# Projections first and value tasks spread over the first pairs, the splits of x moved from the experts stage into the attention loop

## The chip, the cores and the metric

The kernel runs on one core of one Trainium2 chip. The metric is the device time of one execution in microseconds; the kernel before took 1114.61 us, the median of three runs (1113.82 to 1114.85).

## What is computed

A layer that adds attention and a mixture of experts on the same normalised input. x is 8 batches of 512 tokens with 128 features; attention has 16 heads of 64, the experts are 8 with 512 hidden features, of which each token uses 2.

```python
xn = layernorm(x)
# attention, per batch and head; s = HD**-0.5 * adaptive_scale[head]
Q, K, V = xn @ Wq.T + bq, xn @ Wk.T + bk, xn @ Wv.T + bv
attn = softmax(s * Q @ K.T) @ V
a = layernorm(xn + attn @ Wo.T + bo) * gamma + beta
# experts: top 2 of 8 by softmax(xn @ gw.T + gate_b)
e = sum over the two chosen i of (silu(xn @ W1[i].T + b1[i]) @ W2[i].T + b2[i])
out = x + a + e
```

## The kernel before

Three stages follow each other, each a block in which the five engines run programs of their own and meet by semaphores.

**prepare** (to about 84 us) normalises x, keeps its transpose in `yacc` (128 features by 4096 tokens), normalises the weights and sorts the tokens into 72 blocks of 128 by expert.

**experts** (to about 255 us) runs over the 72 blocks. GpSimd's program is `gather(pool, b)` for each block, an indirect DMA of 128 rows, which waits until TensorE has transposed block b - 4. TensorE transposes the gathered block (L486), multiplies by the first weights (L494) and by the second ones (L502). VectorE copies the weights of the coming block into a ring (L546). From block 12 on, behind every second gather, GpSimd's program calls `casts(pool, n)`: each splits one fp32 tensor into two fp32r parts, a high one by a cast (L565) and a low one by a subtraction (L567). n 0 to 7 are the q and k weights, 8 to 15 the value weights, 16 to 23 the x of batches 0 to 7 (from `yacc` to `xs`).

**attention** (from 255 us) runs over 64 pairs p, a pair being two heads of one batch, 8 pairs a batch. `engine_program` calls for each engine a function of p and a half h (0 or 1), from p = -2, so that each pair's projections come two pairs ahead and its maxima one pair ahead. In `pe_half`, half 0 and half 1 each do: a maxima group of pair p + 1 (`pe_maxima`, L730, 4 in a pair), a scores group (`pe_scores`, L720 and L724), another scores group, another maxima group, and two groups of weights times values of the halves before (`pe_values_in`, L741). Behind them half 0 projects q and k of pair p + 2 (`project`, L700 to L702) and, from p = 4 on in even pairs, multiplies by Wo (L807); half 1 transposes the maxima of pair p + 1 (L814) and computes the value task p + 8 (`values`, L708 to L710: three matmuls of 512 columns). A value task i is one 128-token chunk by 512 value columns; batch b needs tasks 8b to 8b + 3 for its pairs 0 to 3 and 8b + 4 to 8b + 7 for its pairs 4 to 7. VectorE reduces each maxima group (L916) and makes the low parts of q and k (L927); ScalarE takes the exponentials (L854) and copies projections (L885, L887), shift (L891) and values (L895) out of PSUM. GpSimd adds exponentials (L1012, three additions a pair), gathers the experts' rows (L1028), and multiplies outputs by reciprocals that a DMA has spread over the partitions (L1038), with some additions of the finished batch between.

PSUM is full: `st_ps` has 4 banks, of which the scores groups take 0 and 1 or 2 and 3 in turn; the q projection and the value tasks use bank 2, the Wo product and the shift bank 3.

Ahead of the loop, TensorE does the value tasks 0 to 7 in banks 2 and 3 in turn, ScalarE copies each out (L1123), and only then `engine_program` begins with the projections of pair 0:

```python
for i in range(8):
    below(pe, v_ready, i - 1)
    values(st_ps[:, 2 + i % 2], i).then_inc(v_mm, 1)
pe.wait_ge(v_ready, 8)
```

Of the kernel before, what the change touches and what calls it, by code (L numbers as in the profile page):

```python
# [17 lines left out]
ALU = mybir.AluOpType  # L18
# [8 lines left out]
NPAIR = H // 2  # L27
# [421 lines left out]
def experts(nc, t):  # L449
# [3 lines left out]
    with ExitStack() as ctx:  # L453
# [128 lines left out]
        with nc.Block() as block:  # L582
# [35 lines left out]
            @block.gpsimd  # L618
            def _(pool):
                for b in range(4):  # L620
                    gather(pool, b)
                for b in range(4, BLOCKS):
                    gather(pool, b)
                    if b >= 12 and b % 2 == 0 and (b - 12) // 2 < 3 * NPAIR:
                        casts(pool, (b - 12) // 2)


def attention(nc, a, t, out):


    with ExitStack() as ctx:
# [28 lines left out]

        consts_set, consts_ready = sem("consts_set"), sem("consts_ready")
        q_mm, k_mm, v_mm, wo_mm = sem("q_mm"), sem("k_mm"), sem("v_mm"), sem("wo_mm")
# [41 lines left out]
        def values(out, i):  # L704
            b, half, c = i // 8, i // 4 % 2, i % 4
            xh, xl = (x[:, c * P:c * P + P] for x in x_parts(b))
            wh, wl = (t.wv[:, part, half * N:half * N + N] for part in range(2))
            nc.tensor.matmul(out, xh, wh, start=True, stop=False)  # L708
            nc.tensor.matmul(out, xh, wl, start=False, stop=False)
            return nc.tensor.matmul(out, xl, wh, start=False, stop=True)  # L710

        def v_to(i):
            return v_sb[:, i // 4 % 3, i % 4]

        def pe_scores(pe, p, s):
# [17 lines left out]
        def pe_values_in(pe, i):  # L733
            p, kc = i // 4, i % 4
            pe.wait_ge(exp_done, i + 1)
            if kc == 0:
                below(pe, o_copied, p)
                pe.wait_ge(v_ready, p // 4 * 4 + 4)
            for head, rows in HEADS:
                c0 = p % 4 * P + head * HD  # L740
                last = nc.tensor.matmul(o_ps[rows], v_sb[:, p // 4 % 3, kc, c0:c0 + HD], e_sb[:, i % 4, head],  # L741
                                        start=kc == 0, stop=kc == 3)
            last.then_inc(pv_done, 1)

        def pe_half(pe, p, h):
            s, i = 2 * h, 4 * p + 2 * h

            if pair_ok(p + 1):
                if h == 0:
                    pe.wait_ge(q_high, p + 2)  # L750
                    pe.wait_ge(k_high, p + 2)
                pe_maxima(pe, p + 1, s)
            if pair_ok(p):
                if h == 0:
                    pe.wait_ge(q_low, p + 1)
                    pe.wait_ge(k_low, p + 1)
                below(pe, exp_done, i - 1)
                if h == 1:
                    below(pe, y_copied, (p - 3) // NPAIR)
                pe_scores(pe, p, s)  # L760
                below(pe, exp_done, i)
                if h == 0:
                    pe.wait_ge(v_ready, min(p + 8, PAIRS))
                else:
                    pe.wait_ge(q_low, min(p + 3, PAIRS))
                    below(pe, y_added, (p - 2) // 2)
                pe_scores(pe, p, s + 1)
            if pair_ok(p + 1):
                pe_maxima(pe, p + 1, s + 1)

            for done in (i - 2, i - 1):
# [31 lines left out]
            if h == 0 and p % 2 == 0 and pair_ok(p - 4):  # L803
                pe.wait_ge(o_ready, p - 2)
                pe.wait_ge(exp_done, min(i + 2, 4 * PAIRS))
                for n in range(2):
                    last = nc.tensor.matmul(wo_ps, t.wo[:, (p - 4 + n) % NPAIR], o_sb[:, (p - 4 + n) % 4], start=n == 0, stop=n == 1)  # L807
                last.then_inc(wo_mm, 1)
            if h == 1 and pair_ok(p + 1):
                below(pe, exp_done, i + 2)  # L810
                below(pe, y_added, (p - 2) // 2)
# [3 lines left out]
                last.then_inc(shift_mm, 1)  # L815
            if h == 1 and pair_ok(p) and pair_ok(p + NPAIR):
                values(v_ps, p + NPAIR).then_inc(v_mm, 1)

# [37 lines left out]
        def act_normalise(act, b, c):  # L856
            act.wait_ge(offset_done, b + 1)
            below(act, stored, (b - 1) * 16)
            return nc.scalar.activation(out_sb[:, b % 2, c], y_tok[:, c], ACT.Identity, bias=offset[:, c:c + 1], scale=rstd[:, c:c + 1])

        def act_half(act, p, h):
            j = (p + 2) % NPAIR
            if pair_ok(p):
                act_exp(act, 4 * p + 2 * h)
                act_exp(act, 4 * p + 2 * h + 1)
            if h == 0 and pair_ok(p - 1):
                act.wait_ge(pv_done, 4 * p)
# [20 lines left out]
            if h == 1 and pair_ok(p + 1):  # L888
                act.wait_ge(shift_mm, p + 2)
                below(act, st_done, 4 * p)  # L890
                nc.scalar.activation(shift[:, (p + 1) % 2], shift_ps, ACT.Copy).then_inc(shift_ready, 1)  # L891
            if h == 1 and pair_ok(p) and pair_ok(p + NPAIR):
                act.wait_ge(v_mm, p + 9)
                below(act, pv_done, p // 4 * 16)
# [130 lines left out]
        def pool_half(pool, p, h):  # L1025
# [13 lines left out]
            if h == 1 and pair_ok(p):  # L1039
# [3 lines left out]
                if p % 2 == 1:  # L1043
                    for got in picked_up:
# [3 lines left out]
                        .then_inc(rows_added, 1)  # L1048

            b = finishing(p, 0)  # L1050
            if h == 0 and b is not None:
# [20 lines left out]
        with nc.Block() as block:  # L1072
# [36 lines left out]
            def _(pe):  # L1109
                for i in range(8):  # L1110
                    below(pe, v_ready, i - 1)
                    values(st_ps[:, 2 + i % 2], i).then_inc(v_mm, 1)
                pe.wait_ge(v_ready, 8)
                pe.wait_ge(consts_ready, 1)
                pe.wait_ge(consts_set, 6)
                engine_program(pe, pe_half)
# [3 lines left out]
            def _(act):  # L1120
                for i in range(8):
                    act.wait_ge(v_mm, i + 1)
                    nc.scalar.activation(v_to(i), st_ps[:, 2 + i % 2], ACT.Copy).then_inc(v_ready, 1)  # L1123
                engine_program(act, act_half)
# [83 lines left out]
```

## Time and profile before

| | |
|---|---|
| time, median of 3 | 1114.61 us (1113.82 to 1114.85) |
| the profiled execution | 1113.91 us |
| its span | 1112.0 us |
| TensorE busy | 1034.1 us, 93% |
| GpSimd busy | 791.4 us, 71% |
| VectorE busy | 673.1 us, 61% |
| ScalarE busy | 630.7 us, 57% |
| mean granted TensorE clock | 0.984 of full |

Times in the profile are microseconds from the start of the span. PE is TensorE's matmuls, PEld its weight loads (which run beside matmuls), DVE VectorE, ACT ScalarE, POOL GpSimd, SP the engine that issues most DMAs. L with a number is a line of the kernel. In a timeline a row with "x2" merges neighbouring instructions, and square brackets hold the idle time of the engine ahead of it and what ended that. The ends of matmuls are modelled; their starts are what to go by.

### The profile page before, as it was taken

To read this page: it belongs to the slowest core of one execution; us is meant where nothing else is said; L and a number is where in the kernel's file an instruction comes from. 1 tells how busy PE (TensorE), PEld (TensorE's weight loads), DVE (VectorE), ACT (ScalarE), POOL (GpSimd) and SP (SyncE) were. 2 spreads that over 40 slices of the span, in tenths; PEclk is the share of its full clock that TensorE was granted. 3 is DMA by queue.
4 is the path that set the end of the run, shared out by engine and by line. 5 is a ranking of instruction groups with operands and counts; after the bars stand their busy time and mean duration, and the time that the engine had idled before them with its cause. 6 is when DMAs were issued, how large, how long until landed. Compare 5 with 4: busy or idle time off the path is not lost. (4 is left out here: it accounts for less than half of the span.)

```text
span 1112.0 us, 18199 instructions
## 1 busy us (share of the span) xinstructions
PE 1034.1 (93%) x6387; PEld 635.4 (57%) x6387; DVE 673.1 (61%) x871; ACT 630.7 (57%) x1141; POOL 791.4 (71%) x535
## 2 busy tenths in 40 slices
PE   4636899896999999999999999999999999999997
PEld 4536899794555555555555555555555555555554
DVE  7493355343566666666656656666666666656665
ACT  3734666563655556555665565556556555655562
POOL 0364688850677777777788777877887787688875
PEclk9968999998999999999999999999999999999999
DMA  7701122121011111112111111111111112111111
GB/s 228 190 1 37 53 68 66 49 65 36 6 25 24 24 25 27 27 32 50 27 25 43 25 25 24 45 25 24 25 43 27 27 32 51 27 25 43 25 24 43
DMA packets 56596, 46.95 MB, mean 42 GB/s; under 512 B 10992, under 2 KB 45120, under 8 KB 56512
## 3 DMA queue, kind: packets, MB, share of 16 engines
q1 hardware_dynamic: 52160, 36.91, 12.9%
q0 software_dynamic: 4352, 8.92, 3.2%
q8 instruction: 53, 0.87, 0.3%
q14 instruction: 31, 0.25, 0.1%
HBM read 20.64 MB, written 8.91 MB: 27 GB/s over the span
## 5 line engine op out<-in xcount | busy, mean ns | idle before, releaser
L916 DVE TENSOR_REDUCE nmax<-m_ps 128x2 f32<-128x1024 f32 x256 | 311.2, 1216 | 98.1 <-PE m_ps L730 97.3
L854 ACT ACTIVATE e_sb<-st_ps 128x1024 f32<-128x1024 f32 x256 | 248.8, 1023 | 132.1 <-PE st_ps L724 129.0
L1012 POOL TENSOR_TENSOR e_sum<-e_sum,e_sb 128x1024 f32<-128x1024 f32 x126 | 299.9, 2380 | 25.9 <-ACT e_sb L854 16.1
L741 PE MATMUL o_ps<-e_sb,v_sb 128*64 128x512 f32 x1024 | 247.9, 605 | 0.0
L1012 POOL TENSOR_TENSOR e_sum<-e_sb 128x1024 f32<-128x1024 f32 x63 | 150.6, 2390 | 46.0 <-ACT e_sb L854 45.2
L1038 POOL TENSOR_TENSOR o_sb<-o_sb,r_rows 128x512 f32<-128x512 f32 x62 | 78.2, 1283 | 121.2 <-DMA r_rows<-r_inv 121.2
L922 DVE RECIPROCAL r_inv<-g_ps 128x256 f32<-128x256 f32 x62 | 108.5, 1751 | 51.5 <-PE g_ps L778 51.5
L741 PEld LDWEIGHTS o_ps<-e_sb,v_sb 128*64 128x64 f32 x1024 | 62.2, 136 | 113.9 <-issue 74.3
L927 DVE SCALAR_TENSOR_TENSOR q_lo<-st_ps,bias_all,q_hi 128x512 fp32r<-128x512 f32 x64 | 48.0, 751 | 128.9 <-ACT q_hi L885 128.9
L730 PE MATMUL m_ps<-k_hi,q_hi 64*128 64x512 f32 x512 | 115.9, 448 | 3.7 <-DVE nmax L916 2.7
L551 POOL DMA_INDIRECT exp_x_blk<-xn_rows,slot_token x72 | 81.6, 1134 | 37.3 <-PE exp_x_ps L486 22.5
L891 ACT ACTIVATE shift<-st_ps 128x512 fp32r<-128x512 f32 x64 | 38.2, 597 | 121.5 <-PE st_ps L814 121.5
L523 ACT ACTIVATE exp_hT<-exp_h_ps,exp_w_ring 128x128 f32<-128x128 f32 x288 | 82.4, 371 | 36.9 <-PE exp_h_ps L494 36.7
L720 PE MATMUL st_ps<-q_hi,k_hi 64*128 64x512 f32 x512 | 101.3, 392 | 0.0
L720 PE MATMUL st_ps<-q_hi,k_lo 64*128 64x512 f32 x512 | 100.9, 390 | 0.0
L720 PE MATMUL st_ps<-q_lo,k_hi 64*128 64x512 f32 x512 | 100.8, 390 | 0.0
L724 PE MATMUL st_ps<-shift,heads_one 64*128 64x512 f32 x512 | 100.8, 389 | 0.0
L730 PEld LDWEIGHTS m_ps<-k_hi,q_hi 64*128 64x128 f32 x512 | 48.1, 184 | 73.5 <-issue 57.0
L502 PE MATMUL exp_y_ps<-exp_w_ring,exp_hT 128*128 128x128 f32 x576 | 77.9, 279 | 6.6 <-ACT exp_hT L523 6.6
L494 PE MATMUL exp_h_ps<-exp_xT,exp_w_ring 128*128 128x128 f32 x576 | 77.9, 279 | 0.0
L869 ACT ACTIVATE o_sb<-o_ps 128x512 f32<-128x512 f32 x63 | 37.7, 599 | 68.1 <-PE o_ps L741 68.1
L542 DVE TENSOR_TENSOR exp_y_blk<-exp_y_ps,exp_w_ring 128x128 f32<-128x128 f32 x72 | 21.0, 291 | 91.2 <-PE exp_y_ps L502 91.2
(214 smaller groups left out, 1661.2 us busy)
## 6 DMA issues: line engine op xcount, KB each, us to landing
r_rows<-r_inv SPq DMA_DIRECT2D x248, 64.0 KB, 2.0
y_rows<-exp_y_blk SPq DMA_DIRECT2D x36, 128.0 KB
pre_w_in<-in_w_v SPq DMA_DIRECT2D x16, 256.0 KB, 5.0
pre_xn<-in_x SPq DMA_DIRECT2D x4, 512.0 KB, 5.9
xn_rows<-pre_xn SPq DMA_DIRECT2D x4, 512.0 KB, 7.2
x_in<-in_x SPq DMA_DIRECT2D x8, 256.0 KB, 3.1
out<-out_sb SPq DMA_DIRECT2D x7, 256.0 KB, 2.6
exp_x_blk<-xn_rows,slot_token POOLq DMA_INDIRECT x72, 2.9
```

The lines of the kernel that those rows point to most:

```text
L494: last = nc.tensor.matmul(h_ps[:, b % 2, c * P:c * P + P], w_ring[:, b % RING, c * P:c * P + P], xT[:, b % 2], start=True, stop=True)
L523: last = nc.scalar.activation(hT[:, b % 2, c], h_ps[:, b % 2, c * P:c * P + P], ACT.Silu, bias=w_ring[:, b % RING, B1_AT + c:B1_AT + c + 1])
L551: pool.indirect_dma_start(x_blk[:, b % 4], None, t.xn_rows, bass.IndirectOffsetOnAxis(ap=t.slot_token[:, b:b + 1], axis=0))\
L720: nc.tensor.matmul(st_ps[:, bank + head], k[rows, b3, kc], q[rows, b3], start=n == 0, stop=False)
L724: last = nc.tensor.matmul(st_ps[:, bank + head], heads_one[rows], shift[rows, p % 2], start=False, stop=True)
L730: last = nc.tensor.matmul(m_ps[:, head], q_hi[rows, p % 3, qt * P:qt * P + P], k_hi[rows, p % 3], start=True, stop=True)
L741: last = nc.tensor.matmul(o_ps[rows], v_sb[:, p // 4 % 3, kc, c0:c0 + HD], e_sb[:, i % 4, head], start=kc == 0, stop=kc == 3)
L854: nc.scalar.activation(e_sb[:, i % 4], st_ps[:, s % 2 * 2:s % 2 * 2 + 2], ACT.Exp).then_inc(exp_done, 1)
L916: nc.vector.tensor_reduce(nmax[:, p % 2, qt, 0:P:HD], m_ps[:], axis=AX.X, op=ALU.max, negate=True).then_inc(max_done, 1)
L922: nc.vector.reciprocal(r_inv[:, cols], g_ps[:, cols]).then_inc(r_done, 1)
L1012: nc.gpsimd.tensor_tensor(e_sum[:, p % 4], first, e_sb[:, i % 4], ALU.add).then_inc(e_added, 1)
L1038: nc.gpsimd.tensor_tensor(o, o, r_rows[:, n], ALU.mult).then_inc(o_ready, 1)
```

## The change

1. In the experts stage GpSimd splits x of batches 0 and 1 only; `casts` runs for n up to 17.
2. The splits of batches 2 to 7 are in `pool_half`: the cast for batch b = p // 8 + 2 in half 0 of the pairs with p % 8 = 1, the subtraction in half 0 of those with p % 8 = 4. TensorE waits for them (`x_split`) ahead of the first value task of each batch.
3. The loop of eight value tasks ahead of the attention loop is gone. The projections of pair 0 come first. Value tasks 0 to 3 follow one each behind the four maxima groups of pair 0, in banks 0 and 1; ScalarE copies them out in `act_half` at p = -1.
4. Value tasks 4 to 7 stand at the end of half 0 of pairs 0 to 3, in bank 3, each with a copy by ScalarE. `v_count` gives the place of a task in the new order of completion.

```diff
@@ experts, GpSimd
-                    if b >= 12 and b % 2 == 0 and (b - 12) // 2 < 3 * NPAIR:
+                    if b >= 12 and b % 2 == 0 and (b - 12) // 2 < 2 * NPAIR + 2:
                         casts(pool, (b - 12) // 2)
@@ attention
+        def v_count(i):
+
+            return i + 1 if i < 4 or i >= 8 and i > 11 else 2 * i - 3 if i < 8 else 2 * i - 10
...
-                pe.wait_ge(v_ready, p // 4 * 4 + 4)
+                pe.wait_ge(v_ready, v_count(p // 4 * 4 + 3))
...
+        def pe_first_values(pe, i):
+            below(pe, v_ready, i - 1)
+            values(st_ps[:, i % 2], i).then_inc(v_mm, 1)
+
@@ pe_half
                 pe_maxima(pe, p + 1, s)
+                if p == -1:
+                    pe_first_values(pe, s)
...
                 below(pe, exp_done, i - 1)
+                if i == 0:
+                    pe.wait_ge(v_ready, 4)
...
                 if h == 0:
-                    pe.wait_ge(v_ready, min(p + 8, PAIRS))
+                    pe.wait_ge(v_ready, v_count(min(p + 7, PAIRS - 1)) if p > 0 else 4)
                 else:
+                    if p < 4:
+                        pe.wait_ge(v_ready, v_count(p + 4))
                     pe.wait_ge(q_low, min(p + 3, PAIRS))
...
                 pe_maxima(pe, p + 1, s + 1)
+                if p == -1:
+                    pe_first_values(pe, s + 1)
...
+            if h == 0 and 0 <= p < 4:
+                pe.wait_ge(exp_done, i + 2)
+                values(wo_ps, p + 4).then_inc(v_mm, 1)
             if h == 1 and pair_ok(p + 1):
+                if p == -1:
+                    pe.wait_ge(consts_ready, 1)
+                    pe.wait_ge(consts_set, 6)
...
             if h == 1 and pair_ok(p) and pair_ok(p + NPAIR):
+                if p % NPAIR == 0 and p > 0:
+                    pe.wait_ge(x_split, p // NPAIR * 2)
                 values(v_ps, p + NPAIR).then_inc(v_mm, 1)
@@ act_half
+        def act_first_values(act, i):
+            act.wait_ge(v_mm, i + 1)
+            nc.scalar.activation(v_to(i), st_ps[:, i % 2], ACT.Copy).then_inc(v_ready, 1)
...
+            if p == -1:
+                act_first_values(act, 2 * h)
+                act_first_values(act, 2 * h + 1)
...
+            if h == 0 and 0 <= p < 4:
+                act.wait_ge(v_mm, v_count(p + 4))
+                nc.scalar.activation(v_to(p + 4), wo_ps, ACT.Copy).then_inc(v_ready, 1)
@@ pool_half
+            b = p // NPAIR + 2
+            if h == 0 and 0 <= p and b < B and p % NPAIR in (1, 4):
+                xh, xl = x_parts(b)
+                if p % NPAIR == 1:
+                    nc.gpsimd.tensor_copy(xh, t.yacc[:, b * N:b * N + N]).then_inc(x_split, 1)
+                else:
+                    pool.wait_ge(x_split, 2 * b - 3)
+                    nc.gpsimd.tensor_tensor(xl, t.yacc[:, b * N:b * N + N], xh, ALU.subtract).then_inc(x_split, 1)
@@ the programs of TensorE and ScalarE
-                for i in range(8):
-                    below(pe, v_ready, i - 1)
-                    values(st_ps[:, 2 + i % 2], i).then_inc(v_mm, 1)
-                pe.wait_ge(v_ready, 8)
-                pe.wait_ge(consts_ready, 1)
-                pe.wait_ge(consts_set, 6)
                 engine_program(pe, pe_half)
...
-                for i in range(8):
-                    act.wait_ge(v_mm, i + 1)
-                    nc.scalar.activation(v_to(i), st_ps[:, 2 + i % 2], ACT.Copy).then_inc(v_ready, 1)
                 engine_program(act, act_half)
```

## Rows read from the trace of the kernel before

**Rows 1.** Busy time by stage, the later part of the experts stage (window, length, engines).

```profile
core 0: us, PE busy (x) PEld busy (x) DVE busy (x) ACT busy (x) POOL busy (x), PEclk, DMA share, GB/s
196.00:226.00 30.00, 23.99 (x205) 22.85 (x204) 11.85 (x24) 16.27 (x61) 26.22 (x25) 1.00 0.19 54
```

**Rows 2.** Timeline of TensorE: start, length, instruction; transposes of gathered blocks, experts stage.

```profile
196.24 0.27 PE L486 MATMUL exp_x_ps<-ident,exp_x_blk 128*128 128x128 f32 x1
199.28 0.33 PE L486 MATMUL exp_x_ps<-ident,exp_x_blk 128*128 128x128 f32 x1 [0.98 <-DMA exp_x_blk<-xn_rows,slot_token]
...
226.36 0.27 PE L486 MATMUL exp_x_ps<-ident,exp_x_blk 128*128 128x128 f32 x1
...
247.22 0.27 PE L486 MATMUL exp_x_ps<-ident,exp_x_blk 128*128 128x128 f32 x1
```

**Rows 3.** Timeline of GpSimd, two blocks of the experts stage with one split.

```profile
201.35 1.18 POOL L551 DMA_INDIRECT exp_x_blk<-xn_rows,slot_token  x1 [0.15 <-issue]
...
203.77 1.09 POOL L565 CAST xs<-yacc 128x512 fp32r<-128x512 f32 x1
204.95 1.27 POOL L567 TENSOR_TENSOR xs<-yacc,xs 128x512 fp32r<-128x512 f32 x1
206.36 1.12 POOL L551 DMA_INDIRECT exp_x_blk<-xn_rows,slot_token  x1 [0.15 <-issue]
```

**Rows 4.** Timeline of all engines, the start of the attention stage.

```profile
255.24 0.47 PE L708 MATMUL st_ps<-wv,xs 128*128 128x512 f32 x1 [2.68 <-PEq L582]
...
256.97 0.23 DVE L1130 CAST heads_one<-heads_f 128x128 fp32r<-128x128 f32 x1 [4.08 <-POOL heads_f L1143]
...
262.52 0.50 PE L700 MATMUL st_ps<-xs,wqk 128*128 128x512 f32 x1 [0.69 <-ACT v_sb L1123]
...
264.93 0.75 DVE L927 SCALAR_TENSOR_TENSOR k_lo<-g_ps,bias_all,k_hi 128x512 fp32r<-128x512 f32 x1
...
265.04 0.50 PE L730 MATMUL m_ps<-k_hi,q_hi 64*128 64x512 f32 x2 [0.87 <-ACT k_hi L887]
...
274.02 1.11 PE L814 MATMUL st_ps<-ident,nmax 128*128 128x128 f32 x4 [1.32 <-DVE nmax L916]
...
275.78 1.28 ACT L854 ACT_TABLE_LOAD   x1
...
277.61 1.97 ACT L854 ACTIVATE e_sb<-st_ps 128x1024 f32<-128x1024 f32 x2 [0.54 <-PE st_ps L724]
```

**Rows 5.** Busy time by stage, with the granted clock, ahead of the first exponential.

```profile
267.30:274.00 6.70, 4.07 (x12) 2.29 (x10) 5.02 (x5) 1.37 (x2) 0.00 (x0) 0.75 0.00 0
274.00:277.30 3.30, 3.28 (x14) 2.52 (x16) 1.23 (x1) 1.88 (x2) 0.00 (x0) 0.51 0.00 0
```

**Rows 6.** Busy time by stage, the attention loop.

```profile
330.00:1080.00 750.00, 749.80 (x4353) 401.54 (x4352) 479.82 (x497) 438.18 (x575) 583.69 (x344) 1.00 0.13 31
```

**Rows 7.** Timeline of pair 1: projections, then the transposes and the shift copy.

```profile
291.81 0.40 PE L702 MATMUL st_ps<-xs,wqk 128*128 128x512 f32 x1
...
292.52 0.39 PE L702 MATMUL g_ps<-xs,wqk 128*128 128x512 f32 x1
...
297.20 0.66 PE L814 MATMUL st_ps<-ident,nmax 128*128 128x128 f32 x4
...
297.90 0.60 ACT L891 ACTIVATE shift<-st_ps 128x512 fp32r<-128x512 f32 x1 [1.65 <-PE st_ps L814]
```

**Rows 8.** Timeline of GpSimd, pairs 1, 9, 12 and 13.

```profile
295.40 2.37 POOL L1012 TENSOR_TENSOR e_sum<-e_sum,e_sb 128x1024 f32<-128x1024 f32 x1 [2.66 <-ACT e_sb L854]
...
398.87 1.27 POOL L1038 TENSOR_TENSOR o_sb<-o_sb,r_rows 128x512 f32<-128x512 f32 x1 [3.99 <-DMA r_rows<-r_inv]
...
437.22 4.90 POOL L1012 TENSOR_TENSOR e_sum<-e_sum,e_sb 128x1024 f32<-128x1024 f32 x2 [0.88 <-ACT e_sb L854]
...
444.80 2.38 POOL L1012 TENSOR_TENSOR e_sum<-e_sb 128x1024 f32<-128x1024 f32 x1 [1.57 <-ACT e_sb L854]
```

**Rows 9.** Two lines of VectorE: least, median and greatest length in ns.

```profile
L546 DVE COPY exp_w_ring<-w x72: 750/758/1298, 88.3 to 247.6; 128x1156 f32 x72
...
L916 DVE TENSOR_REDUCE nmax<-m_ps x256: 1162/1226/1229, 265.6 to 1084.4; 128x2 f32<-128x1024 f32 x128
```

More of the change, by code:

```diff
@@ L659, in attention @@
         q_ps, k_ps, v_ps, shift_ps, wo_ps, yT_ps = st_ps[:, 2], g_ps[:], st_ps[:, 2], st_ps[:, 3], st_ps[:, 3], st_ps[:, 0]
-        consts_set, consts_ready = sem("consts_set"), sem("consts_ready")
+        consts_set, consts_ready, x_split = sem("consts_set"), sem("consts_ready"), sem("x_split")
         q_mm, k_mm, v_mm, wo_mm = sem("q_mm"), sem("k_mm"), sem("v_mm"), sem("wo_mm")
@@ L704, in values @@
         def values(out, i):
-            b, half, c = i // 8, i // 4 % 2, i % 4
+            b, half, c = i // NPAIR, i // 4 % 2, i % 4
             xh, xl = (x[:, c * P:c * P + P] for x in x_parts(b))
@@ L891, in act_half @@
                 nc.scalar.activation(shift[:, (p + 1) % 2], shift_ps, ACT.Copy).then_inc(shift_ready, 1)
+            if h == 0 and 0 <= p < 4:
+                act.wait_ge(v_mm, v_count(p + 4))
+                nc.scalar.activation(v_to(p + 4), wo_ps, ACT.Copy).then_inc(v_ready, 1)
             if h == 1 and pair_ok(p) and pair_ok(p + NPAIR):
-                act.wait_ge(v_mm, p + 9)
+                act.wait_ge(v_mm, v_count(p + NPAIR))
                 below(act, pv_done, p // 4 * 16)
```

## The prediction

> **What bounds the kernel now.** I read the busy time by stage first, then the order of work on TensorE and GpSimd inside the two stages that the change touches. In the attention loop TensorE is busy 749.80 of 750.00 us, GpSimd 583.69, VectorE 479.82, ScalarE 438.18 [rows 6]. The reader is to see that work added on TensorE there adds its own length, and that the other engines have room. In the later part of the experts stage it is otherwise: TensorE is busy 23.99 of 30.00 us at full clock and GpSimd 26.22 [rows 1]. The timeline of TensorE names the cause: every second transpose of a gathered block comes late, released by the gather's DMA [rows 2]. The timeline of GpSimd says why the gather is late: from one gather that follows a split of x to the next is 206.36 - 201.35 = 5.01 us, with a cast of 1.09 and a subtraction of 1.27 us inside [rows 3]. The third place is the start of attention: the first matmul starts at 255.24, the first softmax exponential at 277.61 us [rows 4], and TensorE's clock falls there [rows 5].
>
> **Part 1, the splits leave the experts stage.** Six of the eight splits of x (batches 2 to 7) go. The first of the six sits between the transposes at 196.24 and 199.28; the wait of the last ends before 226.36. These two ends are 12 blocks and 30.12 us apart. Without splits a block takes (247.22 - 226.36) / 11 = 1.896 us [rows 2]. Twelve blocks at that pace are 22.76 us. Gain: 30.12 - 22.76 = **7.4 us**. What is next late? TensorE itself: the step of 1.896 us is its own matmuls. GpSimd then has 5.01 - 2.36 = 2.65 us of work for two blocks that take TensorE 3.79 us [rows 2, 3], so it runs ahead until the buffers hold it. Lowest gain: if the wait followed another cause (the landing of the DMA, say) it stays, and the gain is 0; 7.4 is also the highest, since the stage can't pass TensorE's pace.
>
> **Part 2, the start of attention.** Before, eight value tasks run from 255.24 until the first projection at 262.52: 7.28 us [rows 4]. After, the projection of pair 0 starts at the stage's first instruction. I count from there (0) and rebuild the chain with durations of rows. The distance projection to first maxima is 265.04 - 262.52 = 2.52 us [rows 4]. VectorE first waits for the constants, which delays its two low parts by some 0.3 us: the heads_one cast is at 256.97 and takes about 0.2, and the low parts take 0.75 each [rows 4]; first maximum from 3.45 to 4.68 (1.23 each [rows 9]). Value task 0 runs on TensorE between 3.0 and 3.9, in the time when it waited. Second maxima matmuls 4.73, value task 1 behind them until 5.9, projections of pair 1 (six matmuls at 0.235 us, [rows 7]) until 7.4. The second maximum ends at 6.5; q's low part fills VectorE from 7.5 to 8.25, after which the third maximum runs to 9.5, k's low part to 10.2, and the fourth maximum to 11.5. Value tasks 2 and 3 lie under these. Transposes at **11.55**; before they stood at 274.02 - 255.24 = 18.78. From there on ScalarE sets the pace: 0.70 us until the shift copy can start, 0.60 for it (both at full clock, 297.90 - 297.20 and the copy's row [rows 7]), 1.28 for the table load [rows 4]: first exponential at 11.55 + 2.6 = **14.15** against 277.61 - 255.24 = 22.37. TensorE with shift, scores and maxima at full clock needs about 2.2 us for the same, so it is covered. Gain: **8.2 us**. The projection of pair 2 waits for the second exponential of pair 0 in both kernels, so the gain is still there when the loop gets into its stride.
>
> Of these 8.2 us, some 1.6 hang on the clock. In the kernel before it was 0.75 of full over 267.30 to 274.00 and 0.51 over 274.00 to 277.30 [rows 5], that is at 1.2 GHz for about half of the first stretch and all of the second, right after a stretch in which TensorE did little but four short maxima groups while it waited for VectorE. If it falls in the new start too, the step of 0.235 us becomes 0.43: value task 1 and the projections of pair 1 (nine matmuls) cost 9 x 0.195 = 1.75 us more, nearly all on the chain. Then the gain is 6.5, and no less than 6.0 if the scores are slow too. I take 8.2, since value tasks now stand in the gaps.
>
> What page and rows make of the clock: the Trainium skill, "TensorE: Matmul & The Clock Gate", under "What's actually happening", says that the low clock is the default and recent activity lifts it. The trace agrees so far as the low stretches stand behind the emptiest one. By that rule the start keeps full clock and the sum is the one with 8.2; a reader who distrusts it takes the one with 6.5.
>
> **Part 3, value tasks 4 to 7 in pairs 0 to 3.** Each adds three matmuls to TensorE where it is never idle: 292.52 - 291.81 = 0.71 us for three [rows 7], so 4 x 0.71 = **2.8 us** lost. The task is behind the projections, which already wait for the same exponentials, so its own wait costs nothing. Queued behind it are the next maxima and the scores. The copy out (0.6 us on ScalarE, after k's high part) must end before the second score group of the next half pair, which starts some 1.2 us behind the first maxima: about 0.4 us of room. If that cover is gone, or the extra semaphore wait breaks the run of matmuls, it is up to 0.6 us more each: bounds 2.8 and 5.2. Below 2.8 is excluded: TensorE does these matmuls, and has no gap there.
>
> **Part 4, twelve GpSimd operations in the attention loop.** 6 x (1.09 + 1.27) = 14.2 us of work. The casts stand in pairs 1, 9, 17, ..., each behind the first addition. In pair 1 GpSimd is idle for 2.66 us behind it; from pair 9 on it waits there for the DMA of the reciprocals, 3.99 us in pair 9 [rows 8]: hidden. The subtractions stand in pairs 4, 12, ...: in pair 12 GpSimd waits 0.88 us for ScalarE at just that place, and again 1.57 us ahead of the addition at 444.80 [rows 8], so 1.27 us is soaked up within a pair. Queued behind are additions 2 and 3 of that pair; TensorE needs them one pair later. Cost taken: **0**. Bounds: 0 below (nothing is removed from this loop), 14.2 above. I take the low end because both idle rows are longer than the operation that goes into them. The two semaphore waits of TensorE on the split are fulfilled four pairs before: 0.
>
> **Sum.** -7.4 - 8.2 + 2.8 = -12.8 us. The profiled execution took 1113.91 us, its span is 1112.0, so 1.9 us lie around it and stay. That gives 1101.1 for it, and against the median of 1114.61, 0.7 above it, **1101.8 us**.
>
> **Rivals.**
> The forecast, chance 0.70, with 1099.5 to 1103.5 as its own range.
> (a) The clock falls in the new start: 8.2 becomes 6.5, 1103.5; 0.14. For it: the pause between the stages, 2.7 us, now meets a projection with waits behind it. Against: value tasks fill the gaps.
> (b) The gather is not late because of the splits: part 1 gives half or nothing, 1105.5 to 1109.2; 0.05. Against: the waits stand beside splits only.
> (c) Value tasks cost 5.2 in place of 2.8, or lengthen the chain of the maxima by half of what they left: 1104 to 1106; 0.06.
> (d) The change does not shorten the start, because the chain of VectorE takes up what was gained (part 2 gives 0): 1110.0; 0.02. Against: VectorE waits there for TensorE and ScalarE.
> (e) Slower. In the attention loop GpSimd's lateness does not drain: in each of the twelve places TensorE, waiting for sums, stands for the operation's length, 14.2 us, and VectorE's reductions under it stretch as the copies of the experts stage do, whose longest is 1.30 against 0.76 us [rows 9], 12 x 0.54 = 6.5. Together +20.7, less 12.8: +7.9, 1122.5. It decides from a cost of 12.8 / 6 = 2.1 us a batch, and a batch brings 2.36 us of work, so it needs nearly full exposure. Against: the idle rows, and the reductions, which run under GpSimd's additions already and never take over 1.229 us [rows 9]. Chance 0.03.
> The Trainium skill, "SBUF — State Buffer", under "Who interferes with whom", holds that GpSimd and VectorE block each other on a shared port pair, but that a reduction never does; by it the 6.5 of (e) would be 0 and (e) would end at 1116. This trace agrees, with the 1.229.
>
> **Range and chances.** The forecast's own range with (a), and most of (c), reaches 1106; a little of (b) makes the upper end 1107. Below, 1099: the forecast less about 3 us, for what a start without low clock could add and for the disturbance of VectorE's copies that is gone. A measurement of this kernel can tell about 0.2% (2.2 us) from no change. Faster by more than that: all but (e), and a remainder of unknown hindrance: 0.95; the same 0.02; slower 0.03.
>
> **What would show it.** Part 1: the transposes of gathered blocks stand 1.9 us apart from 196 us on, and the stage ends near 248 in place of 255. Part 2: q's first projection is TensorE's first instruction after the pause, the first exponential 14 us behind it, TensorE's granted clock near 1.0 between them. Part 3: each of pairs 0 to 3 gets 0.7 us longer than it was. Part 4: GpSimd's wait for the reciprocals is 2.9 us in place of 4.0 in pairs 9, 17, ..., and the pairs from 4 on keep their lengths. The forecast is wrong if a pair with a split gets longer, or if the gather still comes late.

## The result and the profile after

| kernel | median | runs | ratio to the kernel before, with its interval |
|---|---|---|---|
| before | 1114.21 us | 1113.33 to 1114.85 | 1 |
| changed | 1101.24 us | 1101.07 to 1103.03 | 0.9888 [0.9871, 0.9905] |

13.0 us less, where 12.8 were forecast (1101.8 us). The profiled execution is the slowest of its four, 1103.03 us with a span of 1101.0; against that of before (1113.91) it shows only 10.9 of the 13.0 us. So the terms below explain what this one execution gained, and about 2 us of what the medians gained stay outside them; `after_again` below shows where a part of the 2 us lies.

**Experts stage.** TensorE's timeline, to set beside [rows 2]:

```profile
191.28 0.27 PE L486 MATMUL exp_x_ps<-ident,exp_x_blk 128*128 128x128 f32 x1
194.86 0.33 PE L486 MATMUL exp_x_ps<-ident,exp_x_blk 128*128 128x128 f32 x1 [1.52 <-DMA exp_x_blk<-xn_rows,slot_token]
196.82 0.27 PE L486 MATMUL exp_x_ps<-ident,exp_x_blk 128*128 128x128 f32 x1
198.72 0.27 PE L486 MATMUL exp_x_ps<-ident,exp_x_blk 128*128 128x128 f32 x1
...
240.43 0.27 PE L486 MATMUL exp_x_ps<-ident,exp_x_blk 128*128 128x128 f32 x1
```

196.82 to 240.43 are 23 blocks, 1.896 us each; the same 23 blocks lay 196.24 to 247.22 before. That is 43.61 against 50.98 us: 7.37 us gained, the 7.4 of the forecast. From 190 us on one late gather is left, behind the second split, which stayed in the stage: 1.52 us of idle at 194.86 (0.97 at the same block before). The stage by window, beside [rows 1], has no idle time of TensorE left:

```profile
196.00:240.00 44.00, 44.00 (x397) 44.00 (x397) 22.23 (x46) 30.35 (x116) 30.13 (x22) 1.00 0.28 69
```

**Start of attention.** All engines, beside [rows 4]:

```profile
248.44 0.47 PE L700 MATMUL st_ps<-xs,wqk 128*128 128x512 f32 x1 [2.67 <-PEq L582]
...
249.50 0.63 PE L701 MATMUL g_ps<-xs,wqk 128*128 128x512 f32 x1
...
250.16 0.23 DVE L1164 CAST heads_one<-heads_f 128x128 fp32r<-128x128 f32 x1 [4.07 <-POOL heads_f L1177]
...
251.44 0.80 PE L734 MATMUL m_ps<-k_hi,q_hi 64*128 64x512 f32 x2 [0.87 <-ACT k_hi L918]
...
253.74 0.79 PE L734 MATMUL m_ps<-k_hi,q_hi 64*128 64x512 f32 x2
...
255.05 0.63 PE L709 MATMUL st_ps<-wv,xs 128*128 128x512 f32 x1
255.48 0.63 PE L710 MATMUL st_ps<-wv,xs 128*128 128x512 f32 x1
...
261.50 0.63 PE L836 MATMUL st_ps<-ident,nmax 128*128 128x128 f32 x4 [0.52 <-DVE nmax L950]
...
262.17 0.60 ACT L922 ACTIVATE shift<-st_ps 128x512 fp32r<-128x512 f32 x1 [0.55 <-PE st_ps L836]
...
262.78 1.28 ACT L878 ACT_TABLE_LOAD   x1
...
264.08 1.94 ACT L878 ACTIVATE e_sb<-st_ps 128x1024 f32<-128x1024 f32 x2
```

Projection to transposes is 261.50 - 248.44 = 13.06 us (18.78 before, 11.55 forecast), to the first exponential 264.08 - 248.44 = 15.64 us (22.37 before, 14.15 forecast). From the transposes on it goes as predicted: 2.58 us, set by shift copy and table load. What is 1.5 us longer lies in front, and the windows say why (busy PE, PEld, DVE, ACT, POOL, then the granted clock):

```profile
249.40:256.20 6.80, 5.93 (x14) 3.22 (x14) 4.09 (x5) 2.03 (x4) 1.56 (x6) 0.50 0.39 106
256.20:264.08 7.88, 6.69 (x38) 4.23 (x39) 4.93 (x5) 5.00 (x8) 0.00 (x0) 1.00 0.00 0
```

For 6.8 us TensorE ran at 1.2 GHz: its matmuls of 512 columns stood 0.43 us apart (255.05 and 255.48), no longer 0.23. Counted from the first projection, the four maxima groups start at 3.00, 5.30, 9.08 and 11.15 us; in the kernel `warm` below, which kept full clock, they start at 2.50, 4.45, 7.16 and 9.24. So 0.50 us is lost ahead of the first group, 0.35 ahead of the second, 1.07 between the second and the third, where value task 1 and the projections of pair 1 stand, and none behind it.

**Pairs 0 to 3.** ScalarE's copies of q's high part mark the pairs:

```profile
267.07 0.69 ACT L916 ACTIVATE q_hi<-st_ps,bias_all 128x512 fp32r<-128x512 f32 x1 [1.05 <-PE st_ps L702]
...
317.34 0.69 ACT L916 ACTIVATE q_hi<-st_ps,bias_all 128x512 fp32r<-128x512 f32 x1 [0.29 <-PE st_ps L702]
```

Four pairs in 50.27 us. The same two marks stood in the kernel before at

```profile
280.63 0.69 ACT L885 ACTIVATE q_hi<-st_ps,bias_all 128x512 fp32r<-128x512 f32 x1 [1.05 <-PE st_ps L702]
...
328.12 0.69 ACT L885 ACTIVATE q_hi<-st_ps,bias_all 128x512 fp32r<-128x512 f32 x1 [0.28 <-PE st_ps L702]
```

which is 47.49 us: the value tasks cost 2.78 (2.8 forecast).

**GpSimd in the loop**, pairs 9 and 12, beside [rows 8] (L1088 is the moved cast, L1091 the moved subtraction):

```profile
384.68 0.60 POOL L1088 CAST xs<-yacc 128x512 fp32r<-128x512 f32 x1
388.00 2.52 POOL L1072 TENSOR_TENSOR o_sb<-o_sb,r_rows 128x512 f32<-128x512 f32 x2 [2.71 <-DMA r_rows<-r_inv]
...
425.35 1.29 POOL L1091 TENSOR_TENSOR xs<-yacc,xs 128x512 fp32r<-128x512 f32 x1
426.59 4.90 POOL L1046 TENSOR_TENSOR e_sum<-e_sum,e_sb 128x1024 f32<-128x1024 f32 x2
```

The cast sits in the wait for the reciprocals, the subtraction where 0.88 us of idle was. From the last mark, which stands in pair 4, to the end of the span nothing is longer: 1101.0 - 317.34 = 783.7 us, before 1112.0 - 328.12 = 783.9.

**The account of this execution.** 7.37 us by the 23 blocks, 6.73 by the start (22.37 - 15.64) and 0.2 by the loop are gained; 2.78 by the value tasks and 0.58 by the late gather, behind which the 23 blocks begin at 196.82 in place of 196.24, are lost. That is 10.9 us; the spans differ by 11.0.

### The profile page after: what moved, and what is told of

Same layout as the page of the kernel before. It is cut to its first block and busy times, and to the rows that moved or that the text cites. A ratio compares the mean times of both kernels' runs of the same rounds, so it can differ in the third digit from the quotient of the medians.

```text
span 1101.0 us, 18199 instructions
## 1 busy us (share of the span) xinstructions
PE 1032.4 (94%) x6387; PEld 635.6 (58%) x6387; DVE 672.4 (61%) x871; ACT 629.4 (57%) x1141; POOL 791.8 (72%) x535
## 5 line engine op out<-in xcount | busy, mean ns | idle before, releaser
L551 POOL DMA_INDIRECT exp_x_blk<-xn_rows,slot_token x72 | 87.0, 1208 | 39.5 <-PE exp_x_ps L486 27.2
L502 PEld LDWEIGHTS exp_y_ps<-exp_w_ring,exp_hT 128*128 128x128 f32 x576 | 70.4, 193 | 8.3 <-ACT exp_hT L523 8.3
```

What stands on the lines that cost most here:

```text
L502: last = nc.tensor.matmul(y_ps[:, b % 2, 0:D], hT[:, b % 2, c], w_ring[:, b % RING, W2_AT + c * D:W2_AT + c * D + D], start=c == 0, stop=c ...
L551: pool.indirect_dma_start(x_blk[:, b % 4], None, t.xn_rows, bass.IndirectOffsetOnAxis(ap=t.slot_token[:, b:b + 1], axis=0))\
```

## Experiments

All ratios are to the kernel before in runs on the same chip. Its median there was 1114.38 us beside the first four kernels, 1115.08 beside the next four, 1113.53 beside the three behind them and 1114.68 beside the last.

### Either half alone, and the moved operations by themselves

splits_only, parts 1 and 4 in the kernel before:

```diff
-                    if b >= 12 and b % 2 == 0 and (b - 12) // 2 < 3 * NPAIR:
+                    if b >= 12 and b % 2 == 0 and (b - 12) // 2 < 2 * NPAIR + 2:
@@ and the change's block in pool_half with the waits on x_split; the eight value tasks stay ahead of the loop
```

> The kernel before with the splits of x moved (parts 1 and 4 of the prediction) and the start of attention left as it was. My theory: the waits of TensorE beside six splits go (7.4 us) and the twelve operations in the attention loop cost nothing, so about 1114.2 - 7 = 1107 us (one gather may still come late beside the second split, 0.6 us), and the pairs of the loop keep their lengths to 0.1 us. Rival (e), GpSimd's lateness is paid in the loop: 1107 plus up to 20 us, and the pairs with p % 8 = 1 and 4 get longer. Rival (b), the gather is late for another cause: near 1114, and blocks still 5.0 us for two.

Measured: 1106.73 us, 0.9931 [0.9918, 0.9945], 7.65 less than before. Its blocks from 197 us on are 1.9 us apart. Rivals (b) and (e) fall here.

Its start of attention, which is that of the kernel before, shows something that the kernel before did not show in its one profile: the clock can fall right behind the pause there too, while eight value tasks fill TensorE.

```profile
250.00:253.00 3.00, 3.00 (x8) 2.12 (x7) 0.23 (x1) 1.42 (x3) 1.24 (x3) 0.52 0.60 160
```

From its first value task (248.66) to its first projection (257.20) it takes 8.54 us; in `ops_added`, with the same start, it is 8.59 and the clock is low there too. The kernel before took 7.28.

start_only, parts 2 and 3, all splits in the experts stage:

```diff
@@ against the changed kernel
-                    if b >= 12 and b % 2 == 0 and (b - 12) // 2 < 2 * NPAIR + 2:
+                    if b >= 12 and b % 2 == 0 and (b - 12) // 2 < 3 * NPAIR:
@@ pool_half: the block with x_split goes; pe_half: its wait goes
```

> The changed kernel with all eight splits back in the experts stage and none in the loop (parts 2 and 3 alone). My theory: the start gains 8.2 us where TensorE keeps full clock and about 6.6 where it falls to 1.2 GHz, and four value tasks cost 2.8: 1114.2 - 5.4 = 1108.8 at full clock, 1110.5 with the low clock. If the two halves of the change are independent, this gain and that of the splits alone add up to the 13.0 us of the whole; a rival says that they share a cause (the phase in which the stages meet), and then the sum misses 13.0 by over 1 us.

Measured: 1109.47 us, 0.9952 [0.9938, 0.9966], 4.91 less. Its profile has the low clock in the start and 15.63 us to the first exponential, as the changed kernel has. The late gathers are back:

```profile
200.22 0.33 PE L486 MATMUL exp_x_ps<-ident,exp_x_blk 128*128 128x128 f32 x1 [1.19 <-DMA exp_x_blk<-xn_rows,slot_token]
202.18 0.27 PE L486 MATMUL exp_x_ps<-ident,exp_x_blk 128*128 128x128 f32 x1
205.38 0.33 PE L486 MATMUL exp_x_ps<-ident,exp_x_blk 128*128 128x128 f32 x1 [1.13 <-DVE exp_w_ring L546]
```

Of its eight waits of this kind from 190 us on the profile puts five down to the gather and three, as that at 205.38, to VectorE's copy of the block's weights; in the kernel before it is six and one. Without the splits (splits_only) both kinds are gone behind 195 us. Which of the two would be late without the other no run separates.

The two halves add up to 12.56 us; the whole, run beside them, gained 12.54. Each of these has an interval of about 1.5 us to either side, so the agreement to 0.02 is luck, but nothing speaks for a common cause of 1 us or more.

ops_added, the kernel before with the twelve operations a second time in the loop:

```diff
@@ splits_only, with the experts stage as before
-                    if b >= 12 and b % 2 == 0 and (b - 12) // 2 < 2 * NPAIR + 2:
+                    if b >= 12 and b % 2 == 0 and (b - 12) // 2 < 3 * NPAIR:
```

> The kernel before, with all its splits in the experts stage, and in the attention loop the twelve split operations a second time (they write the same values again) with TensorE's waits on them. It prices part 4 by itself. My theory: 0, that is 1114.2 within 0.5 us, and GpSimd's wait for the reciprocals in pairs 9, 17, ... shrinks from 4.0 to about 2.9 us. Rival (e): between +2 and +20 us.

Measured: 1113.71 us, 0.9993 [0.9984, 1.0002]: no cost that can be told from none. GpSimd's wait for the reciprocals in pair 9 went from 3.99 to 3.44 us (2.9 expected; the cast took 0.61 us here, not 1.09).

after_again, the changed kernel unaltered:

> The changed kernel, unaltered, once more. Its first profile showed TensorE at 1.2 GHz from 249.4 to 256.2 us, and that execution took 1103.0 us where three others took 1101.1 to 1101.4. My theory: an execution takes about 1101.2 where the clock stays up in the start of attention and up to 1.8 us more where it falls there, so the times come in two groups, and the profile's time goes with the clock that it shows. Rival: the 2 us come from elsewhere (DMA, the first stage), and a profile with the low clock in the start can take 1101.2.

Measured: 1101.84 us (1101.52 to 1102.72), 0.9889 [0.9874, 0.9904]. The times did not fall into two groups. The profiled execution, 1101.72 us, had the low clock too, but for half as long, and 262.91 - 247.87 = 15.04 us to the first exponential. Here are a window, the matmul that starts the stage and that exponential:

```profile
252.50:255.90 3.40, 3.40 (x10) 2.48 (x11) 1.23 (x1) 0.82 (x2) 0.00 (x0) 0.55 0.16 46
```

```profile
247.87 0.47 PE L700 MATMUL st_ps<-xs,wqk 128*128 128x512 f32 x1 [2.69 <-PEq L582]
...
262.91 1.02 ACT L878 ACTIVATE e_sb<-st_ps 128x1024 f32<-128x1024 f32 x1
```

So the rival was half right: 1101.7 us is to be had with a low clock. The times of the first measurement say so too: the executions of 1103.03 and of 1101.07 us have the same mean clock, 0.984 over the whole execution. From the first exponential to the end of the span both profiles take 836.8 and 836.9 us; they differ by 0.6 us in the start and by 0.6 in the stages ahead of it. The rest of the 2 us is not shown by any profile of this kernel.

### The price of a value task

values_twice:

```diff
             if h == 0 and 0 <= p < 4:
                 pe.wait_ge(exp_done, i + 2)
+                values(wo_ps, p + 4)
                 values(wo_ps, p + 4).then_inc(v_mm, 1)
```

> The changed kernel with the value tasks 4 to 7 computed twice in their places (the second time over the first, one copy out). It prices part 3. My theory: TensorE has no gap in pairs 0 to 3, so the twelve more matmuls cost 4 x 0.71 = 2.8 us: 1104.3. Rival: a part of the 2.8 is waits and copies around the tasks, and doubling the matmuls alone costs clearly less or, where the copy now comes late for the next scores, more (up to 5).

Measured: 1104.82 us, 0.9908 [0.9891, 0.9924]. Four pairs, by the same marks as above, take 318.93 - 265.90 = 53.03 us, 2.76 more than with single tasks:

```profile
265.90 0.69 ACT L917 ACTIVATE q_hi<-st_ps,bias_all 128x512 fp32r<-128x512 f32 x1 [1.06 <-PE st_ps L702]
...
318.93 0.69 ACT L917 ACTIVATE q_hi<-st_ps,bias_all 128x512 fp32r<-128x512 f32 x1 [0.30 <-PE st_ps L702]
```

A second task costs what the first one did (2.78), so the price in the loop is the three matmuls; copy and waits are hidden.

### Is there more room in the start?

values_early, all eight tasks between the maxima:

```diff
         def pe_first_values(pe, s):
+            for i in (2 * s, 2 * s + 1):
+                below(pe, v_ready, i - 1)
+                values(st_ps[:, i % 2], i).then_inc(v_mm, 1)
@@ and no task at the end of half 0 of pairs 0 to 3
```

> The changed kernel with all eight first value tasks between the maxima of pair 0, two behind each group, and none in pairs 0 to 3. If the gaps that TensorE leaves while it waits for VectorE's maxima were wide enough for more, this wins the 2.8 us back. By my count at full clock a group with two tasks takes 0.45 + 1.41 + 0.35 = 2.2 us against a chain of 1.85 to 2.1 us for a maximum, and the second gap holds the projections too, so the start gets some 1.5 us longer: net -1.4, 1100.1 us. At the low clock (two tasks 2.6 us) the start gets 3 us longer and nothing is won: 1101.5. A third possibility: the denser work keeps the clock up, and with that it is up to 2 us faster than the changed kernel.

Measured: 1100.63 us, 0.9865 [0.9849, 0.9881]. Its profile had the low clock again, for 6.8 us as in the first profile of the changed kernel: 17.07 us to the first exponential, 1.4 more than there, against 2.8 won in the loop. The forecast of 3 us more at the low clock was too dark: the low stretch covers the first two gaps only. Denser work behind the pause did not keep the clock up in this profile.

gaps, two tasks where TensorE stands idle:

```diff
@@ pe_half; the order of completion, the waits and ScalarE's copies follow
+            if h == 0 and p == 0:
+                values(o_ps[:], 5).then_inc(v_mm, 1)
             if h == 0 and pair_ok(p + 2):
                 below(pe, exp_done, i + 2)
...
-            if h == 0 and 0 <= p < 4:
+            if h == 0 and p == -2:
+                values(wo_ps, 4).then_inc(v_mm, 1)
+            if h == 0 and p in (1, 2):
                 pe.wait_ge(exp_done, i + 2)
-                values(wo_ps, p + 4).then_inc(v_mm, 1)
+                values(wo_ps, p + 5).then_inc(v_mm, 1)
```

> The changed kernel with two of the tasks 4 to 7 put where TensorE stands idle: one between the projections of pair 0 and its first maxima (the 0.87 us that ScalarE takes for q and k), one in pair 0 while TensorE waits 1.4 us for the second exponential, in a bank that is free until the first weights-times-values group. Two stay in pairs 1 and 2. My theory: 2 x 0.71 = 1.4 us less at full clock, about 1.0 if the clock is low in the start (a task of 1.3 us does not fit in the first gap): 1100.1 to 1100.5 us. Rival: the copies out, which now stand ahead of q's high part on ScalarE, delay pair 2's projections, and nothing is won.

Measured: 1100.71 us (1096.44 to 1102.47), 0.9857 [0.9836, 0.9878]. The scatter is wide (why one execution took 1096.44 is not shown) and the interval overlaps that of the changed kernel, so the times alone do not settle it. The profile does: both tasks lie in front of a wait that is still there, on the matmul behind them.

```profile
252.86 0.39 PE L710 MATMUL st_ps<-wv,xs 128*128 128x512 f32 x1
253.29 0.60 ACT L933 ACTIVATE v_sb<-st_ps 128x512 f32<-128x512 f32 x1
253.44 0.50 PE L734 MATMUL m_ps<-k_hi,q_hi 64*128 64x512 f32 x2 [0.19 <-ACT k_hi L926]
...
265.73 0.40 PE L710 MATMUL o_ps<-wv,xs 128*128 128x512 f32 x1
266.51 0.60 ACT L901 ACTIVATE v_sb<-o_ps 128x512 f32<-128x512 f32 x1
266.68 0.50 PE L700 MATMUL st_ps<-xs,wqk 128*128 128x512 f32 x1 [0.55 <-ACT e_sb L883]
```

This one profile had full clock from its first projection (250.95) to the first exponential (264.68), 13.73 us apart. Its execution is the slowest of the four all the same, 1102.47 us: its attention stage begins 2.5 us later than that of the changed kernel, and the stages ahead of it are where that was lost. Attention by itself is compared below.

table_early:

```diff
                 act_first_values(act, 2 * h)
+                if h == 0:
+                    act.wait_ge(consts_set, 6)
+                    nc.scalar.activation(warm[:], eps[:], ACT.Exp)
                 act_first_values(act, 2 * h + 1)
```

> The changed kernel with one tiny exponential on ScalarE between its first two value copies, so that the table load (1.28 us) falls into a gap of ScalarE and not ahead of the first exponential. My theory of the start says that from the transposes on ScalarE sets the pace (shift copy, table load) and TensorE is ready some 0.5 us earlier: the first exponential comes 2.1 us behind the transposes in place of 2.6, and the kernel takes 1101.5 - 0.5 = 1101.0 us. Rival: TensorE's scores set the pace there, and nothing changes.

Measured: 1102.32 us (1100.71 to 1103.55), 0.9879 [0.9863, 0.9896], which can't be told from the changed kernel. Inside the profile the step is there:

```profile
262.72 0.63 PE L836 MATMUL st_ps<-ident,nmax 128*128 128x128 f32 x4 [0.51 <-DVE nmax L953]
...
264.74 1.94 ACT L878 ACTIVATE e_sb<-st_ps 128x1024 f32<-128x1024 f32 x2 [0.76 <-PE st_ps L728]
```

2.02 us from the transposes in place of 2.58, and now released by TensorE. The 0.56 us were drowned in that execution by the clock, which was low for 10.2 us around the pause, longer than in any other profile of the new start: 16.34 us from the first projection. The four executions fall in two by their mean clock: 1103.55 and 1103.26 us at 0.981 and 0.982, 1100.71 and 1101.37 at 0.985.

### What drops the clock

warm, TensorE's program in the experts stage:

```diff
+                pe.wait_ge(a_kept, NPAIR)
+                for _ in range(2):
+                    nc.tensor.matmul(a_ps[:].rearrange("p i d -> p (i d)"), t.ident[:], t.yacc[:, 0:4 * P], start=True, stop=True)
```

> The changed kernel with two fp32 matmuls of 512 columns (about 0.9 us each, result not used) at the end of TensorE's experts program, where it then stands 2.7 us until the stage has ended. It asks what makes the clock fall in the start of attention: five profiles of kernels with the new start show the low clock for 3.4, 3.4, 6.8, 6.8 and 10.2 us in that neighbourhood, a sixth (gaps) none. My theory: the pause between the stages does it; with the pause mostly filled the low clock is gone or rarer, the first exponential comes 14.2 us behind the first projection in place of 15.0 to 15.6, and the median is 0.8 to 1.8 us below that of the changed kernel, 1099.8 to 1100.8, with less scatter. Rival: the gaps among the maxima do it, then the profile shows the low clock again behind 250 us and the time stays at 1101.5. The two matmuls themselves lie under the wait for the last stores and cost nothing; if they don't, the pause gets longer than 2.7 us.

(The low stretches counted there leave out one: six profiles showed 3.4, 3.4, 6.8, 6.8, 6.8 and 10.2 us, and gaps none.)

Measured: 1099.57 us (1098.90 to 1100.26), 0.9875 [0.9859, 0.9892]. Timeline, and the clock of the start:

```profile
243.72 1.88 PE L601 MATMUL exp_a_ps<-yacc,ident 128*128 128x512 f32 x4
246.56 0.47 PE L703 MATMUL st_ps<-xs,wqk 128*128 128x512 f32 x1 [0.95 <-PEq L582]
...
257.71 0.63 PE L839 MATMUL st_ps<-ident,nmax 128*128 128x128 f32 x4 [0.51 <-DVE nmax L953]
```

```profile
246.50:260.30 13.80, 11.11 (x54) 7.00 (x56) 8.83 (x10) 7.04 (x11) 2.56 (x7) 1.00 0.19 52
```

The pause is 0.95 us, the clock stays full, and projection to transposes is 11.15 us, to the first exponential (260.29) 13.73. The gaps among the maxima are as before, so they do not bring the clock down by themselves here.

gaps_table, the two local improvements together (edits as above):

> Both local improvements: two value tasks moved into TensorE's idle stretches and the early table load. The profile of the first took the start at full clock in 13.7 us, with 1.4 us of value tasks saved in the loop; that of the second had the first exponential 2.0 us behind the transposes in place of 2.6. They touch different waits, so they add: 1101.5 - 1.4 - 0.5 = 1099.6 us, give or take 1 us for the clock. Rival: the earlier first exponential is given back at the second one, and it equals the kernel with the gaps alone (1100.7).

Measured: 1099.05 us (1098.35 to 1100.79), 0.9871 [0.9855, 0.9888]. 14.26 us to the first exponential at a mean clock of 0.88. The sum of the two was expected, and the median is near it (1099.6); its interval does not exclude that only one counted. Its profile has the pause and the low clock again, for 3.4 us.

best, these two and the filled pause:

> The two local improvements and the two filling matmuls together. If the pause is what drops the clock: 1099.6 - 1.0 = 1098.6 us; if it is not, as with the two improvements alone, 1099.6.

Measured: 1098.25 us (1097.12 to 1099.69), 0.9859 [0.9843, 0.9876], full clock in the start.

best_again, the same kernel:

> The kernel with both local improvements and the filled pause once more. So far seven of eight profiles with an unfilled pause and the new start show the low clock there and both with a filled one don't. If the pause is the cause, this third one shows full clock from the first projection to the first exponential (13.2 us apart) and the ratio comes out at 0.986 again; if the two were luck, it shows the low clock with some seven chances in eight.

Measured: 1098.87 us (1098.56 to 1099.50), 0.9857 [0.9840, 0.9873]. Full clock, and 261.78 - 248.60 = 13.18 us to the first exponential:

```profile
247.00:260.50 13.50, 10.57 (x43) 6.05 (x43) 7.62 (x9) 7.17 (x12) 2.57 (x7) 1.00 0.26 63
```

**Attention by itself.** The stages ahead of it differ by up to 3.3 us between profiles of kernels that are alike there (attention begins at 247.64 in gaps_table and at 250.95 in gaps). The distance from the first matmul of attention to the end of the span leaves that out:

| kernel | first matmul of attention to the end | clock ahead of the first exponential |
|---|---|---|
| before | 856.76 us | low at times |
| changed, two profiles | 852.56, 851.83 | low at times |
| warm | 850.84 | full |
| gaps | 849.55 | full |
| best, best_again | 848.64, 848.90 | full |

At full clock the two tasks in idle stretches are worth 850.84 - 849.55 = 1.29 us (1.4 expected), and both local improvements together 1.9 to 2.2 (1.9 expected). By the same measure the low clock cost the two profiles of the changed kernel 1.0 and 1.7 us.

**Count of profiles.** With the new start and the pause of 2.7 us, seven of eight have TensorE at 1.2 GHz somewhere around the first projection or between it and the first exponential; with the pause filled, none of three. All three profiles with the old start have it too, two of them right behind the pause. Filling the pause is the one edit that moved it; value tasks behind it, eight in a row (the old start) or two by two (values_early), did not. The mean clocks of whole executions point the same way: over the 33 executions of kernels with the new start and the open pause the median is 0.984 (0.981 to 0.989), over the 12 with the filled one 0.987 (0.985 to 0.988). Why the clock stays up in one profile of eight with the open pause is not shown.

The last kernel has the lowest medians of the study, 15.3 and 15.8 us under the kernel before and 2.3 to 3.3 more than the changed one gained. Its ratios (0.9859, 0.9857) can't be told from that of gaps (0.9857); the table above is what sets them apart.

## Why the prediction was right

**What bounds, and part 1.** Right by its own steps: six waits beside splits, 7.37 us measured on the same 23 blocks against 7.4, and 7.65 by time for the half alone. The stage then ran at TensorE's own pace of 1.896 us a block, as said. The six splits stand at 193.84 to 218.84 us, the first of them ahead of the transposes at 196.24 and not behind it as I wrote; the six waits that I counted are theirs all the same. Not foreseen: the gather behind the second split landed 0.6 us later than before, which this profile pays. And the waits are not the gather's alone: one of the six the profile puts down to the weight copy.

**Part 2, the start.** The chain was right, and two steps of it were off in opposite ways. At full clock the rebuilt chain gives 11.55 us to the transposes; the warm kernel shows 11.15, since k's low part, which I let delay the first maximum, delays it less and every group starts a little earlier. The tail of 2.6 us (shift copy, table load) was 2.58, and table_early shows that ScalarE sets it. But the step "the start keeps full clock" failed. I gave rival (a) 0.14; seven of eight profiles say it is the rule. Its size came out near: 6.5 us of gain foretold, 6.73 and 7.33 us measured in the two profiles of the changed kernel, with the 0.4 us of the shorter chain in them. The reason that I gave against it, value tasks in the gaps, was the one that failed: I read the low stretches of [rows 5] as the price of the empty stretch among the maxima, and looked at the pause of 2.68 us only as a point in favour of (a). (The first of these stretches begins near 267.0, behind two short maxima groups and not four.) The sentence of the Trainium skill ("TensorE: Matmul & The Clock Gate", "What's actually happening") fits the runs, and my use of it was wrong: the pause ahead of the stage counts too, since filling it kept the clock at 1.00 in three of three profiles.

**Part 3.** Right: 2.78 us measured against 2.8, doubled tasks 2.76 more. The cover on ScalarE held: the pairs grew by their three matmuls and no more.

**Part 4.** Right: 0. ops_added prices it by itself at 0.9993, and from pair 4 to the end the span is 0.2 us shorter, not longer. The point from which it would decide, 2.1 us a batch exposed, was never near: in the two pairs shown the operation found idle time of its own, and the loop's length says the same of the rest.

**The sum.** 7.65 + 4.91 by the halves, 12.5 to 13.0 for the whole, 12.8 forecast. The start alone was sized at 5.4 net and measured 4.9, the splits at 7.4 and measured 7.65, so the hit to 0.2 us is partly two small misses that cancel, and partly luck: with the low clock in the start my own sum gives 1103.5, and the medians came out at 1101.24 and 1101.84. One reason can be read from the runs, though none of them shows its share: I took the kernel before from one profile at a mean clock of 0.984, while the median of its 36 later executions is 0.982, so the typical execution of before had more low clock to lose than the rows that I summed (its old start took 22.37 us in that profile, 22.27 and 23.21 in the two other profiles with it). Medians of the same kernel from two chips differ by 0.6 us.

**Rivals.** (b) and (e) are excluded by splits_only and ops_added, (c) by the marks of pairs 0 to 3 and by the 11.15 us of warm, (d) by the 15.0 to 15.6 us. (a) happened in most profiles, at the price of 1.3 to 1.9 us by the first exponential (15.04 and 15.64 against 13.73), without the time that I gave it.

## To carry to other kernels

Look for work on a busy engine's neighbour that sits ahead of what the busy engine waits for: TensorE was late here because GpSimd, which issues its gathers, was given splits that nobody needed yet. The split of batch 2, made at 193.84 us, was first read at 388.15, by value task 16. Independent tasks belong into the gaps of a dependency chain, and when a chain is rebuilt in the head from rows, each segment needs its clock: list the idle stretches ahead of it, the pause between two stages among them. A stretch of a few microseconds in which the clock may or may not fall scatters the times by as much as the smaller edits bring, so read those in the trace.

## What was not expected of the hardware

The cast of 128x512 to fp32r took 1.09 us in the experts stage [rows 3] and 0.61 in the attention loop, all six of them, while the subtraction took 1.27 to 1.30 in both, but for one of 1.68:

```profile
L1088 POOL CAST xs<-yacc x6: 605/612/617, 279.8 to 801.3; 128x512 fp32r<-128x512 f32 x6
```

In the experts stage VectorE copies weights at the same time, 0.75 us by itself and up to 1.30 beside a split [rows 9]; in the attention loop it mostly reduces from PSUM. The kernel before holds the test in one place. At seven of the eight splits of x VectorE's copy is under way when the cast starts, and the cast takes 1.07 to 1.09 us. At the second split the cast starts 0.18 us ahead of the copy:

```profile
189.08 0.62 POOL L565 CAST xs<-yacc 128x512 fp32r<-128x512 f32 x1
189.26 1.07 DVE L546 COPY exp_w_ring<-w 128x1156 f32 x1
...
189.78 1.68 POOL L567 TENSOR_TENSOR xs<-yacc,xs 128x512 fp32r<-128x512 f32 x1
```

Here the cast takes 0.62, as in the loop, the copy 1.07 in place of 0.75, and the subtraction, which starts inside the copy, 1.68 in place of 1.27. In these rows it is the later of the two that is longer. The Trainium skill, "SBUF — State Buffer", "Who interferes with whom", says that a VectorE copy can hold a port pair that it shares with GpSimd, so that whichever comes second waits, and that a reduction does not; these rows fit that. So each moved cast got cheaper by 0.5 us just by its new neighbours.

Filling most of a pause with 1.9 us of matmuls whose result nobody uses went with a faster program: 0.9875 against 0.9889 and 0.9888. The intervals of these overlap; the clock rows, 1.00 in three of three, and the 850.84 us of attention against 851.83 and 852.56, are the evidence.
